# Where the first FFN weights and the fourth graph's x rows lie, and when each is loaded

### What is the reference?

```python
def gat_layer(x, adj, W, a_self, a_neigh, b):            # 8 heads of 128
    feat = jnp.einsum('nf,hfo->hno', x, W)
    e = leaky_relu(attn_self[:, :, None] + attn_neigh[:, None, :], 0.2)
    e = e + MASK_VAL * (1.0 - adj)[None, :, :]           # MASK_VAL = -1e10
    alpha = jax.nn.softmax(e, axis=-1)
    out = jnp.einsum('hnm,hmo->hno', alpha, feat) + b[:, None, :]
    return jax.nn.elu(jnp.transpose(out, (1, 0, 2)).reshape(out.shape[1], -1))

# x (4, 1024, 1024), ctx (4, 1024, 256); adj is the layer norm of x
x = x + gat_layer(gat_layer(ctx, adj, W0, ...), adj, W1, ...)     # per graph
# FFN on the 128 rows of each graph with the largest logits
y = _layernorm(x); logits = (y @ Wr + br)[..., 0]
weights, idx = top_k(logits, 128); tokens = sorted(idx)
h = gelu(y[tokens] @ W1 + b1)                            # W1 (1024, 4096)
out_l = h @ W2 + b2                                      # W2 (4096, 1024)
x = x + (y.at[tokens].add(softmax(weights) * out_l))
```

### What was edited?

1. `fw1`, `fw1_hi`, `fw1_lo` move to the place that `x1_last` and `rows` had (over `w0s` and `xa`). Their first load (`sp_first`, 4 x 512 KB) is issued in slot 4 of the fourth graph, where its x rows (2 x 2 MB) were. The up bias follows it there, with a semaphore of its own; the down bias is issued in pass 0.
2. The fourth graph's x goes into the buffer `x1` of the other graphs. `sp_x(e, 3)` is issued after the fourth graph's slots, behind the last rows' store, once graph 2's base output is stored.
3. The first two up chunks are split in slot 7 of the fourth graph, instead of after the tokens' transposes.
4. `rows` is now `x1`, and `last_row` takes the last graph's token rows, so the gather of the last tokens no longer waits for the base output. Graphs 0 to 2's transposes get six banks of their own.
5. Beside the FFN: statistics of tiles 0 to 3 in pass 0's down groups, 4 to 7 in pass 1's chunks; the two norms at the end of those; ranks in the last three groups of pass 1 and the chunks of pass 2; the choice of tokens after group 1 of pass 2, their sum after group 4. The base output is spread over pass 1.

```diff
-            with ExitStack() as shared:
-                s.x1_last = late(shared, "x1_last", [P, NT, D], F32)
-            with ExitStack() as shared:
-                rows = late(shared, "rows", [P, B, D], F32)
+            with ExitStack() as shared:
+                ahead = maker(shared)
+                fw1 = ahead("fw1", [P, FG, KD, P])
+                fw1s = [ahead("fw1_hi", [P, 2, KD, P], F32R), ahead("fw1_lo", [P, 2, KD, P], F32R)]
             w0s = [big("w0_hi", [P, KI, D], F32R), big("w0_lo", [P, KI, D], F32R)]
             xa = big("xa", [P, 4, D])
...
+    last_row = big("last_row", [P, D])
+    rows = s.x1
...
     def xrow(b):
-        return w2[:, b] if b < B - 1 else rows[:, b]
+        return w2[:, b] if b < B - 1 else last_row[:]
...
     def sp_first(e):
         for j in range(FG):
             sp_up(e, 0, j)
-            if j == 1:
-                sp_biases(e)
...
     def pool_tokens(e, b):
-        if b == B - 1:
-            for h in range(2):
-                e.wait_ge(s.base_out[h], B * NT // 2 * 16)
...
     def turned_bank(q):
-        return q % 4 if q < 2 * (B - 1) else 5 + q % 2
+        return q if q < 4 else q + 1 if q < 2 * (B - 1) else 5 + q % 2
...
@@ SyncE, slot 4 of graph 3
                             e.wait_ge(l0_made, B * NQ * KD)
                             e.wait_ge(xa_squared, NB)
-                            s.sp_x(e, b, first=True)
+                            f.sp_first(e)
+                            e.wait_ge(placed, B)
+                            f.sp_bias_up(e)
                     if S in SQUARE_AT:
                         sp_square(e, b * (NT // 2) + SQUARE_AT[S])
...
             for b in range(B):
                 graph(b)
+            sp_rows(e, B - 1, CT - 1)
+            s.sp_x(e, B - 1)
             e.wait_ge(l1_made, B * SLOTS)
-            f.sp_first(e)
-            sp_rows(e, B - 1, CT - 1)
...
@@ VectorE
                     if S == SLOTS - 1:
-                        if not last:
+                        if last:
+                            f.dve_weights(e)
+                        else:
                             dve_turned(e, b * NQ + 3)
                         dve_layer1(e, b, S)
...
-            for b in range(B - 1):
-                f.dve_sum(e, b)
-            for b in range(B - 1):
-                f.dve_turned(e, b)
-            f.dve_weights(e)
+            f.dve_sum(e, 0)
+            f.dve_sum(e, 1)
+            f.dve_turned(e, 0)
+            f.dve_sum(e, 2)
+            f.dve_turned(e, 1)
+            f.dve_turned(e, 2)
 
             def beside(e, p, at):
-                if p == 0 and at < NT:
-                    s.dve_tile(e, B - 1, at)
-                if p == 0 and at == FG + 2 * (B - 1) - 2:
+                if p == 0 and FG <= at < FG + 4:
+                    s.dve_tile(e, B - 1, at - FG)
+                if p == 0 and at == FG + 4:
                     s.dve_norm(e, B - 1, 0)
-                if p == 0 and at == FG + 2 * (B - 1) - 1:
+                if p == 1 and at < FG:
+                    s.dve_tile(e, B - 1, NT // 2 + at)
+                if p == 1 and at == FG:
                     s.dve_norm(e, B - 1, 1)
-                if p == 1 and at == FG - 1:
-                    s.dve_rank(e, B - 1, 0)
-                    s.dve_rank(e, B - 1, 1)
-                if p == 1 and at >= FG:
-                    s.dve_rank(e, B - 1, at - FG + 2)
-                if p == 1 and at == FG + 2 * (B - 1) - 1:
+                if p == 1 and at >= FG + 3:
+                    s.dve_rank(e, B - 1, at - FG - 3)
+                if p == 2 and at < FG:
+                    s.dve_rank(e, B - 1, at + 3)
+                if p == 2 and at == FG - 1:
+                    s.dve_rank(e, B - 1, NT - 1)
                     s.dve_onehot(e, B - 1)
-                if p == 2 and at == 1:
+                if p == 2 and at == FG + 1:
                     s.dve_chosen(e, B - 1)
                     f.dve_tokens(e, B - 1)
-                if p == 2 and at == FG + 1:
+                if p == 2 and at == FG + 4:
                     f.dve_sum(e, B - 1)
...
@@ ScalarE
+                    if S == SLOTS - 1 and b == B - 1:
+                        f.act_weights(e)
                     act_layer1(e, b, S)
...
@@ TensorE
-                if p == 1 and at == 2:
+                if p == 1 and at == FG + 2:
                     s.pe_spread(e, B - 1)
-                if p == 2 and at == 1:
+                if p == 2 and at == FG + 1:
                     s.pe_pick(e, B - 1)
-                if p == 2 and at == FG + 4:
+                if p == 2 and at == FG + 5:
                     f.pe_turned(e, B - 1)
```

More of the change, by code:

```diff
@@ L137, in make_constants, with make_ending @@
     return k
-def make_ending(nc, sb, big, late, sem, k, a, out, rows_of, ps, halves, exact):
+def make_ending(nc, sb, big, sem, k, a, out, rows_of, ps, halves, exact):
     s = Names()
@@ L167, in make_ending @@
     PART = NT // halves
-    with ExitStack() as place:
-        s.w2s = [late(place, "fw2_hi", [P, FG, D], F32R), late(place, "fw2_lo", [P, FG, D], F32R)]
     s.x1 = big("x1", [P, NT, D])
@@ L173, in make_ending @@
     s.diag = big("diag", [P, NT, P])
-    s.x1_last = s.x1
     s.exact = exact
@@ L178, in index_of @@
         return s.index[:, 0 if exact else b]
-    def x1_of(b):
-        return s.x1_last if isinstance(b, int) and b == B - 1 else s.x1
     spread_ps = ps[:, 5:7].rearrange("p a b -> p (a b)")
@@ L226, in sp_x @@
                 e.wait_ge(s.base_out[h], b * (NT // 2 * 16))
-            e.dma_start(x1_of(b)[:, h * NT // 2:(h + 1) * NT // 2],
+            e.dma_start(s.x1[:, h * NT // 2:(h + 1) * NT // 2],
                         a.x[bass.ds(b * N + h * (N // 2), N // 2), :].rearrange("(t p) d -> p t d", p=P)
@@ L237, in pool_x1 @@
                 e.wait_ge(s.x_in[t // (NT // 2)], (b + 1) * 16)
-            e.indirect_dma_start(out=x1_of(b)[:, t], out_offset=None, in_=rows, element_offset=first,
+            e.indirect_dma_start(out=s.x1[:, t], out_offset=None, in_=rows, element_offset=first,
                                  in_offset=bass.IndirectOffsetOnAxis(ap=index_of(b)[:, t:t + 1], axis=0),
@@ L249, in dve_tile @@
         for h in range(2):
-            s.v.inc(e.bn_stats(s.bn[:, t, h], x1_of(b)[:, t, h * HALF:(h + 1) * HALF]))
+            s.v.inc(e.bn_stats(s.bn[:, t, h], s.x1[:, t, h * HALF:(h + 1) * HALF]))
         e.wait_ge(s.v.sem, before)
-        s.v.inc(e.tensor_tensor_reduce(out=s.products, in0=x1_of(b)[:, t], in1=s.wr[:], scale=1.0, scalar=0.0,
+        s.v.inc(e.tensor_tensor_reduce(out=s.products, in0=s.x1[:, t], in1=s.wr[:], scale=1.0, scalar=0.0,
                                        op0=ALU.mult, op1=ALU.add, accum_out=s.dot[:, t:t + 1]))
@@ L291, in act_base @@
         e.wait_ge(s.norm_made, b * halves + t // PART + 1)
-        e.activation(x1_of(b)[:, t], x1_of(b)[:, t], ACT.Identity, scale=s.scale[:, t:t + 1],
+        e.activation(s.x1[:, t], s.x1[:, t], ACT.Identity, scale=s.scale[:, t:t + 1],
                      bias=s.shift[:, t:t + 1]).then_inc(s.base_made, 1)
@@ L297, in sp_base @@
         e.wait_ge(s.base_made, b * NT + t + 1)
-        e.dma_start(out[bass.ds((b * NT + t) * P, P), :], x1_of(b)[:, t]).then_inc(s.base_out[t // (NT // 2)], 16)
+        e.dma_start(out[bass.ds((b * NT + t) * P, P), :], s.x1[:, t]).then_inc(s.base_out[t // (NT // 2)], 16)
     s.sp_base = sp_base
@@ L353, in make_ending, with make_ffn @@
     return s
-def make_ffn(nc, big, sem, k, s, a, out, rows_of, ps, rows, b1_rows):
+def make_ffn(nc, big, w1, w1s, sem, k, s, a, out, rows_of, ps, b1_rows):
     f = Names()
@@ L364, in make_ffn @@
     fxT = [big("fxT_hi", [P, KD, NTOK], F32R), big("fxT_lo", [P, KD, NTOK], F32R)]
-    w1 = big("fw1", [P, FG, KD, P])
-    w1s = [big("fw1_hi", [P, 2, KD, P], F32R), big("fw1_lo", [P, 2, KD, P], F32R)]
     w2 = big("fw2", [P, FG, D])
     b2 = big("fb2", [P, D])
-    w2s = s.w2s
+    w2s = [big("fw2_hi", [P, FG, D], F32R), big("fw2_lo", [P, FG, D], F32R)]
+    last_row = big("last_row", [P, D])
+    rows = s.x1
     b1 = big("fb1", [P, NF])
@@ L388, in make_ffn @@
     w1_src = a.fw1.rearrange("(k p) f -> p k f", p=P)
+    bias_up_in = sem("bias_up_in")
     b1_turned, b1_made = sem("fb1_turned"), sem("fb1_made")
@@ L428, in passes, with sp_bias_up, sp_bias_down @@
             turn(p)
-    def sp_biases(e):
-        e.dma_start(b1_rows[0:NF], a.fb1.rearrange("(c p) -> c p", p=P)).then_inc(bias_in, 16)
+    def sp_bias_up(e):
+        e.dma_start(b1_rows[0:NF], a.fb1.rearrange("(c p) -> c p", p=P)).then_inc(bias_up_in, 16)
+    f.sp_bias_up = sp_bias_up
+    def sp_bias_down(e):
         e.dma_start(b2[:], a.fb2.rearrange("(a d) -> a d", a=1).to_broadcast([P, D])).then_inc(bias_in, 16)
@@ L465, in turn @@
                 sp_down(e, p, j)
+                if first and j == 0:
+                    sp_bias_down(e)
             if beside and isinstance(p, int):
@@ L488, in pool @@
             e.wait_ge(s.base_out[h], B * NT // 2 * 16)
```

(41 more changed lines are left out.)

### What did one profiled run look like?

How to read it: one execution, slowest core, us unless ns; L and a number is a source line. 1 busy time by engine, 2 the same in 40 slices (tenths; PEclk the granted TensorE clock), 3 DMA queues, 4 the chain that set the end, 5 groups by cost and what they waited for, 6 DMA issues and landing times.

```text
span 909.2 us, 9861 instructions
## 1 busy us (share of the span) xinstructions
PE 713.1 (78%) x3428; PEld 603.3 (66%) x3428; DVE 550.0 (60%) x1080; ACT 340.9 (37%) x566; POOL 156.7 (17%) x139
## 2 busy tenths in 40 slices
PE   0054897995788977894537799999898999999992
PEld 0044776874667766783536687978686878788992
DVE  8757685659774587564815996644444433345671
ACT  4615344444451245233305336426041323141570
POOL 0316161353122710050025000110000000001000
PEclk9999898988788888897666899999999999999997
DMA  8912183292336915496559918654041323243640
GB/s 262 319 61 99 46 287 129 77 229 103 131 135 233 219 35 231 175 235 241 229 187 304 268 48 300 197 176 141 25 139 47 94 92 106 79 123 110 211 160 27
DMA packets 94088, 143.39 MB, mean 158 GB/s; under 512 B 7634, under 2 KB 67154, under 8 KB 94036
## 3 DMA queue, kind: packets, MB, share of 16 engines
q1 hardware_dynamic: 84308, 115.44, 37.6%
q0 software_dynamic: 9728, 27.30, 13.0%
HBM read 115.42 MB, written 27.30 MB: 157 GB/s over the span
## 4 chain that ended last, share of the span: by engine, by line
PE 57%; DVE 23%; DMA 8%; ACT 4%; issue 3%; POOL 1%; SPq 1%; ACTq 0%; DVEq 0%
PE ps L728 19%; PE ps L710 17%; PE ps L969 11%; PE ps L920 4%; DMA fw<-in_L_ffn_W_dram 3%; DVE diag L324 2%; DVE bn L250 2%; DVE ps L252 2%; DVE top_at L1008 2%; DMA cs<-in_ctx_dram 2%; DVE top L1007 2%; PE ps L305 1%; ACT exp L933 1%; DVE hT_lo L950 1%; PE ps L1136 1%
## 5 line engine op out<-in xcount | busy, mean ns | idle before, releaser
L728 PE MATMUL ps<-fxT_hi,fw_hi 128*128 128x512 f32 (+2 forms) x352 | 123.1, 350 | 6.0 <-DVE fw_lo L561 3.9
L728 PE MATMUL ps<-fxT_hi,fw_lo 128*128 128x512 f32 (+2 forms) x352 | 122.5, 348 | 0.0
L728 PE MATMUL ps<-fxT_lo,fw_hi 128*128 128x512 f32 (+2 forms) x352 | 122.2, 347 | 0.0
L710 PE MATMUL ps<-fw_hi,hid_hi 128*128 128x512 f32 x256 | 104.7, 409 | 9.1 <-DVE fx L634 5.0
L969 PE MATMUL ps<-w_hi,hT_hi 128*128 128x512 f32 x256 | 109.0, 426 | 0.0
L969 PE MATMUL ps<-w_lo,hT_hi 128*128 128x512 f32 x256 | 106.8, 417 | 0.0
L969 PE MATMUL ps<-w_hi,hT_lo 128*128 128x512 f32 x256 | 106.0, 414 | 0.0
L710 PE MATMUL ps<-fw_lo,hid_hi 128*128 128x512 f32 x256 | 103.4, 404 | 0.0
L710 PE MATMUL ps<-fw_hi,hid_lo 128*128 128x512 f32 x256 | 103.2, 403 | 0.0
L674 ACT ACTIVATE fw_hi<-fw 128x1024 fp32r<-128x1024 f32 x44 | 46.2, 1049 | 137.2 <-PE ps L710 137.1
L561 DVE TENSOR_TENSOR fw_lo<-fw,fw_hi 128x1024 fp32r<-128x1024 f32 x44 | 52.9, 1221 | 50.7 <-ACT fw_hi L652 50.7
(11 more groups left out here) (222 smaller groups left out, 1353.8 us busy)
## 6 DMA issues: line engine op xcount, KB each, us to landing
fw<-in_L_ffn_W_dram SPq DMA_DIRECT2D x88, 512.0 KB, 4.7
xa<-in_x_dram SPq DMA_DIRECT2D x32, 512.0 KB, 5.7
x<-in_x_dram SPq DMA_DIRECT2D x6, 2048.0 KB, 12.0
out_dram<-x SPq DMA_DIRECT2D x24, 512.0 KB, 3.9
layer_rows<-y SPq DMA_DIRECT2D x16, 512.0 KB, 3.1
x<-in_L_xattn_W_dram SPq DMA_DIRECT2D x8, 512.0 KB, 7.7
cs<-in_ctx_dram SPq DMA_DIRECT2D x16, 256.0 KB, 4.7
x_last<-in_x_dram SPq DMA_DIRECT2D x2, 2048.0 KB, 11.1
```

Source lines behind the costliest of these rows:

```text
L710: ins = e.matmul(ps[:, 2 + r % 2], hids[w][:, j, b * P:(b + 1) * P], w2s[x][:, j, h * HALF:(h + 1) * HALF], start=(j == 0 and n == 0), sto ...
L728: ins = e.matmul(ps[:, j % 2, at], w1s[w][:, j % 2, kk], fxT[x][:, kk, at], start=(kk == 0 and i == 0), stop=(kk == KD - 1 and i == 2))
```

### How fast was the old version?

| what | value |
|---|---|
| time, median of 3 (lowest to highest) | 908.07 us (905.55 to 908.52) |
| the profiled execution: its time, its span | 911.0 us, 909.2 us |
| TensorE matmul busy | 713.1 us (78%) |
| VectorE busy | 550.0 us (60%) |
| ScalarE busy | 340.9 us (37%) |
| GpSimd busy | 156.7 us (17%) |
| mean granted TensorE clock | 0.905 of full speed |
| chain that ended last, by engine | PE 57%, DVE 23%, DMA 8%, ACT 4%, issue 3% |

### What was predicted before the run?

Between 410 and 610 us TensorE was taken to wait on a relay of DMA, ScalarE and VectorE. The terms summed to 6 + 3 - 2 + 4 - 3 = 8 us less, 900 us, range 890 to 910.

### Did it help?

About level: a run takes 0.33% more time than it did.

| | before | after |
|---|---|---|
| time, median (lowest to highest) | 908.37 us (905.55 to 913.29) | 911.8 us (909.42 to 915.57) |
| ratio to before, 95% interval | | 1.0033 (1.0021 to 1.0046) |
| span of the profiled execution | 909.2 us | 910.9 us |
| VectorE busy, matmul busy | 550.0 us, 713.1 us | 550.4 us, 711.5 us |

A forecast was written before the change was run, and what follows sets the result against it.

The forecast's parts named there:

- First step: Layer 1 of the fourth graph: context rows wait about 7 us behind up weights instead of 13.17 behind x, 6 us less.
- Second step: Before the FFN: split of first up chunks leaves the path, 3 us less; token gather beside 4 MB of x, 2 more.
- Third step: End of pass 0: pass 1's up weights asked for earlier, half of VectorE's statistics moved to pass 1, together 4 us less.
- Fourth step: Pass 2: only four down groups between token choice and transposes, while the gather takes 6.1 us or more, 3 us more.
- The opposite case: Passes 0 and 1: late x rows stall VectorE and TensorE some 15 us, early weights save 9; about 914 us; slower 0.14.

### Why the prediction of 8 us less was wrong

**The main cause of the measured outcome.** The change made the kernel 0.33% slower, 911.8 us against 908.37, because half of the fourth graph's statistics, a norm and with them its ranks were put behind pass 0, where TensorE then waits for VectorE, while the earlier and rearranged loads gained nothing to pay for that. The sum counted the moved work as a relief and put its cost behind pass 0 at nothing. With the positions of all this put back and the new loads kept, the kernel took 908.77 us against 909.32 (ratio 1.0006, 0.9983 to 1.0029). Eight kernels were traced, one execution each. Three have all the statistics in pass 0: the one before, the changed one with all of those positions put back, and that one with only the choice of the tokens left among pass 2's down groups. Five have half of them in pass 1: the changed one, its schedule put on the old loads, and the changed one with the choice a group earlier, with the choice among the up chunks, or with the x rows loaded later. From TensorE's restart behind its wait in pass 0's down groups to a fixed small matmul in pass 3, the three took 121.2 to 121.4 us and the five 122.6 to 125.1 us, wherever the tokens were chosen. From the start of pass 1 on, which leaves out a slow clock at that restart, it is 107.1 to 107.3 us against 109.9 to 112.1. The whole times agree but would not settle it alone: the intervals of the changed kernel (1.0021 to 1.0046) and of the one with the positions put back overlap. Of the changed kernel, VectorE from pass 1's last statistics on, and TensorE's waits there and in pass 2:

```profile
553.75 1.22 DVE L246 CUSTOM_DVE_ANT_0 ps<-x,wr 128x1024 f32<-128x1024 f32 x1
...
555.01 2.31 DVE L553 TENSOR_TENSOR fw_lo<-fw,fw_hi 128x1024 fp32r<-128x1024 f32 x2
557.23 0.68 DVE L626 TENSOR_TENSOR fx<-fx,ps 128x512 f32<-128x512 f32 x1
...
561.92 1.28 DVE L626 TENSOR_TENSOR fx<-fx,ps 128x512 f32<-128x512 f32 x2
```

```profile
557.97 0.49 PE L700 MATMUL ps<-fw_hi,hid_hi 128*128 128x512 f32 x1 [2.85 <-DVE fx L626]
...
561.69 2.05 PE L299 MATMUL ps<-diag,ones 128*128 128x128 f32 x16 [0.66 <-DVE diag L274]
...
597.29 0.50 PE L700 MATMUL ps<-fw_hi,hid_hi 128*128 128x512 f32 x1 [0.92 <-DVE fx L626]
```

Pass 1's up chunks end 4.9 us ahead of before, measured from the fourth graph's slot 3 in layer 1; 1.7 us of that are small matmuls for the ranks that are still to come. By then VectorE is behind: the add that frees the bank for the third down group starts only at 557.23 us, and the norm (557.8 to 561.9 us) keeps the next two adds and the spread back. Pass 2 begins 0.6 us ahead, and the lead is gone. In pass 2 VectorE has five ranks more to do than before, and the one-hot of the ranks comes at 593.14 us (before: 573.52). In the chain of waits the two last ranks (`diag` L318) and, behind the one-hot, two splits stand ahead of the add that the next down group needs, and TensorE waits 0.92 us for it:

```profile
591.82 1.30 DVE diag L318 x2
...
594.29 2.35 DVE fw_lo L553 x2
596.64 0.61 DVE fx L626
597.29 10.22 PE ps L700 x36
```

**The clock makes the waits dearer.** Pass 2 and pass 3 up to the fixed matmul, in the kernel before and then after (us, PE, PEld, DVE, ACT, POOL busy, granted clock, DMA share, GB/s):

```profile
571.56:609.74 38.18, 36.12 (x192) 32.46 (x192) 21.80 (x31) 15.53 (x20) 6.42 (x6) 1.00 0.59 193
609.74:640.28 30.54, 28.34 (x119) 22.89 (x119) 14.60 (x41) 14.96 (x19) 0.00 (x0) 0.94 0.40 121
572.14:613.44 41.30, 38.32 (x193) 33.67 (x192) 27.48 (x40) 15.42 (x20) 5.69 (x6) 0.96 0.55 178
613.44:642.36 28.92, 26.70 (x118) 21.74 (x118) 14.86 (x41) 14.96 (x19) 0.00 (x0) 1.00 0.40 128
```

Of the 3.1 us that pass 2 took longer, 0.9 are more waiting and 2.2 are longer matmuls. The granted clock of pass 2 is 1.00 in all three kernels with the statistics in pass 0, and 0.96 in all five others. TensorE had waited, beside the 16 small matmuls that pick the tokens, just ahead of the slow part; with the pick among the down groups but the ranks done early, it didn't wait (pass 2: 38.4 us at 1.00). The levels are 1.0 and 0.5 of full speed, 2.4 and 1.2 GHz: the matmuls behind such a wait started 0.43 us apart instead of 0.23. Not all of it is a loss. The kernels with a slow part in pass 2 have none at the start of pass 3, so of 3.1 us that pass 2 lost, 1.6 us came back. In pass 1 four of the five show a slow part behind a wait of 2.8 us (0.86 to 0.93 granted), and the profiled execution of the changed kernel none (1.00); why that one was spared is open.

**First step: the x rows no longer stall the context rows, 6 us less.** Right in kind, too large. Layer 1 ended 4.0 us earlier. From issue to landing the context load took 4.39 us instead of 13.17, but it was issued later: the four up weight loads and the bias kept SyncE for 6.6 us ahead of it. From the issue of the first load ahead to the landing of the context rows it was 11.0 us instead of 14.6, where the sum had 7 in place of 13. The up weights come in runs of 512 bytes, and while they stood in front the full DMA engines moved 299 GB/s (420 to 422 us, share 1.16), where the x rows, in 4 KB runs, had moved 414 (share 1.01). The long issuing goes with what stands in the queue, not with the short runs: of the four loads the first took 0.38 us to issue and the last 2.00, and 35 later loads of the same shape, no two of them back to back, took 0.38 to 0.40 us each. The Trainium skill, Perfetto Trace Analysis, section Optimizing DMA Performance, says that an issuing engine whose track is solid DMA slices is bound by making descriptors, and that large ones are what helps; the 6.6 us look like that, but the measurement decides against it here, since 35 loads of the same shape took 0.4 us each. What exactly holds the issuing back was not tested.

**Second step: the split leaves the path, 3 us less, and the gather takes 2 us more.** This is where the gain of layer 1 went. From the end of layer 1 to the first up matmul it took 28.2 us instead of 25.1 (50.2 to 75.4 us before, 46.2 to 74.4 after, counted from slot 3): the gather rose from 9.79 to 12.77 us, the third graph's rows came later still, and the time that the split had taken was now spent waiting for them. With the x rows issued behind pass 0's down weights instead, the gather took 7.88 us and the first up matmul came 5.5 us earlier: 4 MB beside 3 MB of gathers were under-priced at 2 us. The Trainium skill, DMA: Bandwidth & Descriptors, section Queues, rings and completion order, says that each DMA engine goes round between the queues that have work for it; a gather on one queue that slows with the load on another agrees.

**Third step: pass 1's weights asked for earlier and VectorE relieved, 4 us less.** This is the step that failed. The 24.40 us on which it rested are the time of one weight load from issue to landing; TensorE had work for most of it and waited 3.48 us. After the change its restart in pass 0 came 104.8 us after the slot instead of 105.4, and its wait there had grown to 5.17 us. The DMA engines were full (share 1.07 of the stretch from 500 to 520 us), so asking earlier bought nothing; the 2 MB more are 8 us at the 258 GB/s of the sum, not 7. VectorE fell from 19.46 to 10.15 us busy in that stretch, and with the new loads this moved the restart only from 104.96 to 104.82 us after the slot; with the old loads it was worth 2.2 us (105.4 to 103.2). And the relief had to be paid in passes 1 and 2, which the sum put at nothing: from the start of pass 1 to the fixed matmul in pass 3 it took 109.9 us instead of 107.1.

**Fourth step: too few down groups between choice and transposes, 3 us more.** The size came out, the reason didn't. Pass 2 took 3.1 us longer, but the token rows were there when VectorE came to add them at 608.14 us: it didn't wait. Choosing one group earlier made the kernel slower (915.3 us, ratio 1.0070), and choosing among the down groups with the ranks done early left pass 2 at 38.4 us. What pass 2 waited for was VectorE with the late ranks. That the number came out is luck.

**The opposite case** named for a slower outcome was that late x rows stall VectorE. In the changed kernel they didn't: the adding gather was issued from 477.01 us on, earlier than the 485.43 us of before, and VectorE read x from 519.59 us on without a wait.

**What stays open.** The measured 3.4 us are more than the stages of the one profiled execution show (0.9 us up to the fixed matmul in pass 3). The other kernels with half of the statistics in pass 1 lose 2.3 to 3.9 us against the one before between restart and that matmul. The trace of the changed kernel had a milder clock than its like in two places: none of the slow part in pass 1 that the other four with late statistics show, and pass 0's last 48 down matmuls in 12.8 us, against 13.0 to 14.1 in the other seven kernels. A typical execution probably loses more there; that was not seen. Statistics, norm, ranks, spread and ScalarE's base output weren't moved apart, so how the loss is shared is only read from the waits, nearly all of which, in passes 1 and 2, are for VectorE.

### What carries over to other kernels?

A lead on an early stage is worth what the last of its successors' waits lets through: here 4.0 us at the end of layer 1 met DMA engines that were already full, and 0.6 us of it were left at the restart in pass 0. Before work is taken off an engine in one stretch, look there at what the main engine waits for, and then at how full the helper is where the work goes; relieving a helper that was busy 19 of 20 us was worth 2.2 us with one set of loads and 0.1 with another, and the same work a pass later held the main engine up. Price a small load that others stand ahead of from the issue of the first of them, and at the rate that loads in runs of that length reach (here 299 GB/s, not 414). Before a long issuing time is put down to the shape of a load, look how long the same load takes to issue elsewhere in the trace.

### What did the runs show of the hardware?

A wait of 0.92 to 1.41 us around the 16 tiny matmuls of the pick (1.95 us) came with a drop to half clock in the matmuls behind it in all five kernels that had it, and one of 1.62 us in pass 1's down groups, without tiny matmuls, in none of the three that had it. The drop didn't add up: pass 3 began at full clock where pass 2 had had its slow part (28.9 us at 1.00) and had a slow part where it hadn't (30.5 us at 0.94).

Issuing the same load of 512 KB in 512-byte runs took SyncE 0.38 us for the first of four (0.38 to 0.40 for 35 later ones, no two of them back to back), and 1.04, 1.25 and 2.00 us right behind one, two and three others of its kind; a bias of 16 KB behind those four took 1.73 us. Full DMA engines moved 299 GB/s of these runs and 414 GB/s of 4 KB runs.
